# A quantised feed-forward block whose up projection is made three times and read from PSUM

### What does this kernel compute?

```python
def _L0_ffn_ref(x, w_gate, w_up, w_down):        # x: 2048 rows x 128, I = 384
    x = act_qdq(x)                               # 16 bit: scale = max|x| / 32767 over the whole tensor
    up = act_qdq(x @ lpbq_dequant(w_up).T)
    gate = act_qdq(x @ lpbq_dequant(w_gate).T)
    sig = fixed_qdq_u16(jax.nn.sigmoid(gate))
    gate = act_qdq(gate * sig)
    o = act_qdq(gate * up)
    return o @ lpbq_dequant(w_down).T
...
x = x + tanh(g_xattn[0]) * xattn0(layernorm(x))
x = x + tanh(g_ffn[0]) * _L0_ffn_ref(layernorm(x))
x = x + tanh(g_xattn[1]) * xattn1(layernorm(x))  # causal
x = x + tanh(g_ffn[1]) * scan1(layernorm(x))
```

### What does the change do?

The gate maxima read the PSUM bank, and ScalarE's copy follows them. The up tiles are not stored in f32: they are made three times (t = 12 to 23 for the maximum, 24 to 35 for the size, 36 to 47 for the signed value), each read from PSUM. Parts 2 and 3 take the maximum of the gated product from sizes in one fused pass, and get their sign back later by a clip of the gate to -1..1 and a product with up. The last up tile follows the first down product; the fourth down product is made in three parts amid the score maxima of layer 1, and its residual is taken there too. Cut to its core (semaphore names, clears and some helpers left out):

```diff
@@ ScalarE
-                    for c in range(B):
-                        up_size(c)
-                    for c in range(B):
-                        product_size(c)
-                    up16(0)
-                    up16(1)
-                    product16(2)
-                    up16(2)
-                    product16(3)
-                    up16(3)
-                    product(1)
-                    product(2)
-                    product(3)
+                    gate16(1)
                     for c in range(B):
+                        if c in BY_SIZE:            # BY_SIZE = (2, 3)
+                            gate_size(c)
+                        sigmoid16(c)
+                    for t in range(24, 36):
+                        up_size(t)
+                    product_size(0)
+                    product_size(1)
+                    product_size(3)
+                    up(0)
+                    product16(1)
+                    up(1)
+                    for m in range(NF):
+                        product(0, slice(m, m + 1), m + 1)
+                    up(2)
+                    product(1, slice(0, NF), NF + 1)
+                    up(3)
                     copy_normed("pre", 1, 0)
                     copy_q(1, 0)
+                    product(2, slice(0, NF), 2 * NF + 1)
+                    product(3, slice(0, NF), 2 * NF + 2)
@@ TensorE
                         for b, u in units_at(layer, i, slot):
                             scores_for_top(layer, b, u)
+                            if (layer, i, b, u) == (1, -1, 0, 3):
+                                turn_normed("pre", 1, 1)
+                            if (layer, i, b) == (1, -1, 0) and u in LAST_DOWN_AT:   # (6, 8, 10)
+                                down(B - 1, LAST_DOWN_AT.index(u))
...
                         if t >= FRING:
-                            pe.wait_ge(fev, t - FRING + 1)
+                            bank_read(t - FRING if t < 46 else t - 5)
...
-                    for k in range(2, 4):
-                        global_top(k)
-                    pe.wait_ge(fev, 24)
-                    pe.wait_ge(o_r, 2)
-                    keep_warm(6)
+                    for t in range(13):
+                        linear(t)
+                    global_top(1)
+                    for t in range(13, 29):
+                        linear(t)
+                    global_top(2)
+                    for t in range(29, 34):
+                        linear(t)
+                    global_top(3)
+                    for t in range(34, 45):
+                        linear(t)
                     global_top(4)
-                    keep_warm(2)
-                    pe.wait_ge(sc_r, 5)
-                    keep_warm(4)
-                    for c in range(3):
-                        down(c)
+                    for t in range(45, 47):
+                        linear(t)
+                    down(0)
+                    linear(47)
+                    down(1)
                     turn_normed("pre", 1, 0)
                     project_q(1, 0)
-                    down(3)
-                    turn_normed("pre", 1, 1)
+                    down(2)
@@ VectorE
                 def absmax(t):
-                    dve.wait_ge(fev, t + 1)
+                    dve.wait_ge(fmm, t + 1)
...
+                def gated_size(c):
+                    dve.tensor_tensor_reduce(out=flat(gf, c), in0=flat(gabs, c - BY_SIZE[0]), in1=flat(s16, c), scale=1.0,
+                                             scalar=0.0, op0=ALU.mult, op1=ALU.max,
+                                             accum_out=amax[:, 3, c:c + 1]).then_inc(am_r, 1)
+                def signs(c):
+                    dve.tensor_scalar(flat(sign, c - BY_SIZE[0]), flat(g16, c), -1.0, 1.0, ALU.max, ALU.min).then_inc(sign_r, 1)
+                def signed_up(c):
+                    dve.tensor_tensor(sg, up16(c).rearrange("p m t -> p (m t)"), sg, ALU.mult).then_inc(us_r, 1)
...
-                gated(2)
+                gated_max(1)
                 whole_top(2)
                 scale_of(2)
-                gated_max(2)
-                gated(3)
-                gated_max(3)
+                for c in BY_SIZE:
+                    gated_size(c)
                 part_max(3, B)
+                signs(2)
                 whole_top(3)
                 scale_of(3)
+                product_size(2)
+                factor(1, 1.0, sc[:, 3, 1:2], sc[:, 2, 1:2])
+                outer(2)
+                outer(0)
+                outer(1)
+                outer(3)
+                part_max(4, B)
                 product16(0)
-                for c in range(B):
-                    outer(c)
-                part_max(4, B)
-                product16(1)
                 whole_top(4)
                 scale_of(4)
-                last16(0)
-                dve.tensor_scalar(flat(gf, 0), flat(n2abs, 0), sc[:, 4, 1:2], None, ALU.mult).then_inc(xod_r, 1)
+                for m in range(NF):
+                    last16(0, slice(m, m + 1))
                 last16(1)
-                last16(2)
                 ffn_residual(0)
                 norm_stats("pre", 1, 0)
-                last16(3)
+                signed_up(2)
+                signs(3)
                 norm("pre", 1, 0)
+                for m in range(NF):
+                    last16(2, slice(m, m + 1))
                 ffn_residual(1)
+                q_low(1, 0)
                 norm_stats("pre", 1, 1)
+                signed_up(3)
+                last16(3)
                 ffn_residual(2)
-                q_low(1, 0)
-                norm("pre", 1, 1)
-                ffn_residual(3)
```

More of the change, by code:

```diff
@@ L45 @@
 FRING = SRING + MRING + 2
+BY_SIZE = (2, 3)
+LAST_DOWN_AT = (6, 8, 10)
 WQ, WV, WO = 0, 1, 2
@@ L305, in program, with n2abs, up16 @@
             u16 = sb_here("u16", [P, B, NF, T], I16)
-            uf = sb_here("uf", [P, B, NF, T])
+            uabs = sb_here("uabs", [P, B, NF, T], I16)
+            gabs = sb_here("gabs", [P, len(BY_SIZE), NF, T], I16)
+            sign = sb_here("sign", [P, len(BY_SIZE), NF, T], I16)
             gf = sb_here("gf", [P, B, NF, T])
             g16 = sb_here("g16", [P, B, NF, T], I16)
-            uabs = front[:, :].bitcast(I16).rearrange("p (b m t) -> p b m t", b=B, m=NF)
-            n2abs = s16[:, :, :, :].rearrange("p b m t -> p (b m t)").bitcast(I16).rearrange("p (b m t) -> p b m t", b=B, m=NF)
+            s16i = s16[:, :, :, :].rearrange("p b m t -> p (b m t)").bitcast(I16).rearrange("p (b m t) -> p b m t", b=B, m=NF)
+            def n2abs(c):
+                return gabs[:, c - BY_SIZE[0], :, :] if c in BY_SIZE else s16i[:, c, :, :]
+            def up16(c):
+                return u16[:, c, :, :] if c < B - 1 else g16[:, BY_SIZE[0], :, :]
         score = [bank(f"score{n}") for n in range(SRING)]
@@ L316, in program, with up_bank @@
         fbank = top[1:] + pv + score + top[:1]
+        def up_bank(t):
+            return fbank[t % FRING] if t < 43 else (fbank[1], fbank[2], fbank[3], fbank[6], fbank[0])[t - 43]
         ybank = score + pv
@@ L359, in program @@
         am_r, fam_r, amx_r, sc_r = sem("am_r"), sem("fam_r"), sem("amx_r"), sem("sc_r")
-        xq_r, g16_r, th_r, g2_r, n2_r, u16_r, o_r, n3_r, xo_r = (
-            sem(n) for n in ("xq_r", "g16_r", "th_r", "g2_r", "n2_r", "u16_r", "o_r", "n3_r", "xo_r"))
+        xq_r, g16_r, g16a_r, th_r, g2_r, n2_r, u16_r, o_r, n3_r, xo_r = (
+            sem(n) for n in ("xq_r", "g16_r", "g16a_r", "th_r", "g2_r", "n2_r", "u16_r", "o_r", "n3_r", "xo_r"))
         n16_r, smax_r = sem("n16_r"), sem("smax_r")
-        s16_r, n2a_r = sem("s16_r"), sem("n2a_r")
-        xod_r = sem("xod_r")
-        uabs_r, n2abs_r = sem("uabs_r"), sem("n2abs_r")
+        s16_r = sem("s16_r")
+        gabs_r, uabs_r, n2abs_r, n2d_r, n2a_r, sign_r, us_r = (
+            sem(n) for n in ("gabs_r", "uabs_r", "n2abs_r", "n2d_r", "n2a_r", "sign_r", "us_r"))
         dmm, x2_r = sem("dmm"), sem("x2_r")
@@ L493, in clear_early @@
             def clear_early():
-                pool.wait_ge(fmm, 24)
-                pool.wait_ge(o_r, B)
+                pool.wait_ge(fmm, 4 * 12)
+                pool.wait_ge(n3_r, NF)
                 pool.memset(Q4[1][:, :, :].bitcast(F32), 0.0).then_inc(q4_clear, 1)
+                pool.memset(Q4[2][:, :, :].bitcast(F32), 0.0).then_inc(q4_clear, 1)
             def clear_late():
[L501 to L504, removed]
+                pool.wait_ge(n3_r, NF + 1)
+                pool.wait_ge(us_r, 1)
                 pool.memset(Kd[2][:, :, :, :].bitcast(F32), 0.0).then_inc(kd_clear, 1)
                 normed("pre", 1, 2)
+                pool.wait_ge(dmm, B)
                 pool.memset(Q4[0][:, :, :].bitcast(F32), 0.0).then_inc(q4_clear, 1)
-                pool.wait_ge(dmm, B)
                 pool.memset(Kd[0][:, :, :, :].bitcast(F32), 0.0).then_inc(kd_clear, 1)
@@ L827, in evacuate, with gate16, gate_size @@
                     def evacuate(t):
-                        act.wait_ge(fmm, t + 1)
```

(172 more changed lines are left out.)

2 lines of the change are left out of this document (removed).

### What does the profiler show before the change?

One profiled execution on the slowest core, in us unless ns is written; L12 is line 12 of the kernel. 1 busy time (PEld: TensorE's weight loads), 2 busy tenths in 40 slices (PEclk: granted clock), 3 DMA queues, 4 the chain that ended last, 5 costly groups with the idle time before them and its releaser, 6 DMA issues. The chain is left out here.

```text
span 336.7 us, 4468 instructions
## 1 busy us (share of the span) xinstructions
PE 277.1 (82%) x1424; PEld 162.4 (48%) x1424; DVE 252.7 (75%) x538; ACT 192.0 (57%) x303; POOL 136.9 (41%) x274
## 2 busy tenths in 40 slices
PE   0979899799999779983007888989989998999994
PEld 0648555465534255331006776764655654444462
DVE  5599877888987288899989977987697792442834
ACT  1583366566466656679589731537566557664232
POOL 6768893760040311860002059922286307141100
PEclk9999999999999999998555999999999999999999
DMA  7840100020000000000000002220002000000004
GB/s 209 298 170 20 71 32 10 0 101 10 1 10 1 0 2 0 1 0 0 1 0 0 2 0 93 95 101 2 10 0 101 10 0 10 1 1 2 0 1 125
DMA packets 9687, 12.55 MB, mean 37 GB/s; under 512 B 896, under 2 KB 5376, under 8 KB 9664
## 3 DMA queue, kind: packets, MB, share of 16 engines
q1 hardware_dynamic: 9232, 11.80, 9.9%
q10 hardware_dynamic: 432, 0.47, 0.7%
HBM read 4.27 MB, written 1.05 MB: 16 GB/s over the span
## 5 line engine op out<-in xcount | busy, mean ns | idle before, releaser
L1333 DVE TENSOR_REDUCE sb_nm<-ps_top 128x3 f32<-128x462 f32 (+2 forms) x168 | 96.8, 627 | 22.2 <-PE ps_top L953 12.4
L772 ACT ACTIVATE sb_pr<-ps_score 128x512 f32<-128x512 f32 (+1 forms) x148 | 81.9, 583 | 55.1 <-PE ps_score L985 45.9
L953 PE MATMUL ps_top<-sb_Kd,sb_Q 128*128 128x462 f32 (+3 forms) x240 | 69.7, 345 | 3.6 <-DVE sb_nm L1333 1.4
L985 PE MATMUL ps_score<-sb_Q,sb_Kd 128*128 128x512 f32 x119 | 54.8, 471 | 1.3 <-ACT sb_pr L772 1.0
L953 PEld LDWEIGHTS ps_top<-sb_Kd,sb_Q 128*128 128x128 f32 x240 | 43.3, 189 | 15.7 <-DVE sb_nm L1333 9.2
L985 PEld LDWEIGHTS ps_score<-sb_Q,sb_Kd 128*128 128x128 f32 x119 | 22.2, 188 | 32.0 <-ACT sb_pr L772 26.7
L626 POOL TENSOR_SCALAR sb_var<-sb_mv 128x4 f32<-128x4 f32 x16 | 4.7, 291 | 80.6 <-DVE sb_mv L1296 80.1
L1017 PE MATMUL ps_pv<-sb_pr,sb_V 128*32 128x512 f32 x256 | 34.1, 605 | 0.0
L620 POOL TENSOR_SCALAR_AFFINE_SELECT sb_pr<-sb_pr 128x512 f32<-128x512 f32 x16 | 10.6, 660 | 44.4 <-ACT sb_pr L772 44.4
L643 POOL TENSOR_SCALAR sb_xn<-sb_xr,sb_nmean,sb_rstd 128x128 f32<-128x128 f32 x44 | 19.4, 453 | 1.2
L1353 DVE STREAM_TRANSPOSE sb_oq<-ps_pv 128x512 f32<-128x512 f32 x16 | 10.8, 701 | 11.7 <-PE ps_pv L1017 11.6
(11 more groups left out here) (180 smaller groups left out, 563.2 us busy)
## 6 DMA issues: line engine op xcount, KB each, us to landing
sb_Q<-sb_qh SPq DMA_DIRECT2D x16, 256.0 KB, 2.3
sb_Q<-sb_ql SPq DMA_DIRECT2D x8, 256.0 KB, 3.0
sb_xr<-x SPq DMA_DIRECT2D x4, 256.0 KB, 7.2
out<-sb_xr SPq DMA_DIRECT2D x4, 256.0 KB, 2.5
sb_wsb<-w SPq DMA_DIRECT2D x1, 704.0 KB, 8.4
sb_wf<-wffn SPq DMA_DIRECT2D x1, 576.0 KB, 7.9
sb_wkr<-wkr SPq DMA_DIRECT2D x2, 256.0 KB, 7.1
sb_Q<-sb_nmT SPq DMA_DIRECT2D x16, 32.0 KB
```

Of the source, the lines that this page charges most:

```text
L772: act.activation(pr[:, k % PRING, q0:T], score_bank(B * layer + b, t)[:, q0:T], ACT.Exp, scale=SCALE).then_inc(exp_r, 1)
L953: ins = pe.matmul(cols[:, c0:c1, :], Q4[n % 3][:, g, P * qt:P * qt + P], Kd[n % 3][:, g, j:j + c1 - c0, 0:keys], start=True, stop=not mask ...
L985: ins = pe.matmul(ps[:, :], Kd[n % 3][:, g, j, 0:P], Q4[n % 3][:, g, :], start=True, stop=True, skip_group_check=True)
L1333: dve.tensor_reduce(nm[:, :, :].rearrange("p t h -> p (t h)")[:, f0:f0 + heads], top[k % MRING][:, 0:keys * heads].rearrange("p (h k) -> p ...
```

### How fast was the old version?

| | |
|---|---|
| timed, median of 3 | 338.63 us |
| profiled execution | 338.71 us, span 336.7 us |
| busy, share of the span | PE 82%, DVE 75%, ACT 57%, POOL 41% |
| mean granted TensorE clock | 0.957 |

### What was expected?

VectorE was taken to bound the quantised block, 98% busy from 150 to 170 us. Net 5.5 - 0.75 - 1, about 4 us off, gave 334.7 us, range 331.5 to 338.2.

### Did it help?

About level: a run takes 0.35% less time than it did.

The changed kernel takes 338.08 us (median of nine executions, 336.44 to 339.99) against 338.88 us of the kernel before (nine, 338.58 to 340.25). The ratio on record is 0.9965, with an interval of 0.9949 to 0.9982: faster by a third of one per cent, or 1.2 us (the two medians alone differ by 0.8 us), where the forecast was 334.7 us. The profiled execution is the changed kernel's fastest: 336.44 us, span 334.5 us, granted clock 0.985 (before 0.957).

What follows compares the result with a forecast made beforehand.

Steps and rivals of the forecast that it cites:

- the 24 new products would do the fillers' work too: TensorE, quantised block: busy 4 us of 20, so 24 more products of 0.86 us fit and also replace the fillers.
- the vector work would hardly shrink and the gain lie in waits: VectorE, quantised block: new list sums to about 56 us, as before; the gain comes from waits.
- the waits would give some 5.5 us: Ahead of layer 1's maxima: 5.5 us gained, before taking off 0.75 and 1 us behind their start.
- The products of the gate and their maxima: VectorE, two parts: a product and a maximum of 1.75 us each become one pass like 1.76, 3.5 us off.
- the forecast's list: VectorE's new work: fused passes, sign clips, signed products, up maxima from PSUM; about 56 us in sum, as before.
- The danger: TensorE near 160 us, waiting for scale 2: half clock costs up to 12 us, giving 341 us; slower had chance 0.09.
- The low price: Clock drop near 160 us: likely under 3 us, since 12 fillers ran in 5.46 us as the clock came back.
- scale 5 would be ready at 179 to 181 us instead of 185.7: Quantised block: scale 5 comes at 179 to 181 us instead of 185.7.
- the 1.26 us of waiting there: VectorE's gap ahead of the first normalisation, behind other engines: 1.26 us, among gaps of about 6 us.
- the maxima of layer 1 would start at 199 to 201 us instead of 205.5: Start of layer 1's score maxima: 199 to 201 us instead of 205.5.
- about 1.75 us would be lost behind that start: Amid layer 1's maxima: last residual 0.75 us, plus about 1 us starving from the fourth down product and a transposition.

### Why was the prediction wrong?

The forecast was 334.7 us, in a range of 331.5 to 338.2, with 0.85 on faster. The direction came true (ratio 0.9965, interval 0.9949 to 0.9982), and the median of 338.08 us lies just inside the upper end of the range. But the gain is about 1.2 us by the ratio instead of 4, because TensorE's clock fell to half ahead of the third down product; with the clock held there, the kernel took 334.92 us. Two steps failed, the clock and the account of where the gain would come from.

- **That the 24 new products would do the fillers' work too, which is to keep TensorE busy and its clock up: this step failed, and it is the main cause.** It is true only as far as the up products reach. After the second down product TensorE had 2.2 us of work in 8.1 us, while normalisation, transposition, projection and ScalarE's copies followed each other. The granted clock fell to 0.50 there (1.2 GHz), and the third down product took 4.62 us in one trace and 5.49 in another, for 2.94 at full clock. With twelve filler products (small ones that nobody reads) in that stretch and nothing else edited, the clock stayed at full speed and the kernel took 334.92 us, against 337.76 for the unedited one beside it. These 2.84 us are as much as was missing from the gain. The Trainium skill, on its page "TensorE: Matmul & The Clock Gate", section "What's actually happening", says that "the default state is throttled, and activity releases the throttle". By that rule the traces agree: the clock fell after idle time, and stayed up with fillers. The forecast asked after the clock only in the old idle stretch.
- **That the vector work would hardly shrink and the gain lie in waits: this failed too.** From the moment scale 1 is ready to the first maximum of layer 1, VectorE was busy for 55.4 us before and 51.3 after; its idle time was 6.5 us both times, and 4.5 with the fillers. So the forecast's premise that the waits would give some 5.5 us did not hold. Of the 4.1 us of work, 1.4 only moved out of this stretch, and 2.7 are gone. The products of the gate and their maxima went from 14.0 to 10.6 us, as the forecast had it. Left out of the forecast's list were a conversion of 1.02 us (of the first part's signed product to f32) that went to ScalarE, and the passes that had run slower before: a conversion of 1.02 us had taken 2.65 where GpSimd cleared a buffer, and two together 2.71 instead of 2.02.
- **The danger was named, but in the wrong place.** It was to be a drop of the clock near 160 us while TensorE waits for scale 2. That drop came (clock 0.50 from 158 to 160 us), and VectorE then waited 0.60 us for scale 2. From scale 1 to scale 2 took 18.2 us with the drop, and 17.5 in two traces of edited kernels in which it did not come. So it cost 0.7 us; up to 12 were feared, and under 3 thought likely. The clock was back by 162 us. The low price was estimated from fillers of the old kernel that took 5.46 us "as the clock came back"; in fact the clock was at half (0.50) throughout them, and the same twelve instructions took 2.76 us at full.
- **That scale 5 would be ready at 179 to 181 us instead of 185.7: it was better, 177.4.** No run takes the parts of the change one by one, so how much the maxima from PSUM, the up tiles made again and the fused passes each gave is open.
- **A term was missing for GpSimd ahead of the normalisation.** The forecast counted the 1.26 us of waiting there as before. But two clears of 1.8 us each now stood ahead of GpSimd's variance, and a clip of signs on VectorE that takes 0.55 us took 2.07 beside one. From the end of the statistics to the normalisation it took 2.97 us before and 4.08 after, and 2.57 with one clear moved back behind it. That move alone took the kernel to 335.44 us; added to fillers it took it from 334.9 to 333.4.
- **That the maxima of layer 1 would start at 199 to 201 us instead of 205.5: missed by a little.** They started at 201.2 and 202.5 us in two traces, and at 199.4 with the clock held. Before the change it was 205.98, so the forecast started half a microsecond too low.
- **That about 1.75 us would be lost behind that start (a residual of 0.75 and 1 of starving): too small by half a microsecond.** From the first maximum of the first batch to the end of its last took 12.68 us before and 14.93 after, so 2.25. The waits there were 1.78 us against 0.49, and the residual took 0.74. Still, the place is right: with the fourth down product put back in one piece ahead of the maxima the kernel took 337.95 us, no better.

With the clock held, the kernel took 334.92 us where the forecast said 334.7, but that is in part luck. At the first maximum the gain was then 6.5 us instead of 5.5, and only 1.9 of them were idle time of VectorE between scale 1 and that maximum; 4.2 were work that it no longer had there. Against that stood the half microsecond above and the missing term for the clears.

### What carries over to other kernels?

When a change pulls a serial chain of other engines together, look at what TensorE does during the chain in the new order, not where it idled in the old one, and price the first products behind a gap at half clock. If the old schedule had fillers, ask of every gap of some microseconds whether it still has them; here 12 small products, 5.7 us of TensorE time that was idle, gave back 2.8 us. When clears or other side work move earlier, look at which short operation on the critical chain now stands behind them on that engine. And to see whether a gain is in work or in waits, take the busy and the idle time of the engine that sets the pace between the same two events, before and after: here the idle time was the same 6.5 us.

### What was unexpected of the hardware?

The loss was not the same in each execution. Two traces of the changed kernel agree within 0.1 us up to the normalisation at 188.1 us, yet the clock came back around 198 us in one and after 200 in the other, and the spans are 334.5 and 336.1 us. With the gaps filled the spread of the times shrank from 4.6 us (twelve executions) to 1.3 (five). The Trainium skill, on the page "TensorE: Matmul & The Clock Gate", section "What's actually happening", says that the transition point varies between executions, by half a microsecond either way, since the monitor does not restart with the kernel. The two traces agree that it varies; here the return differs by more than 2 us.

A clip of 128x1536 int16 values on VectorE took 2.07 us while GpSimd cleared a buffer (184.67 to 186.48 us) and 0.55 us while it did not. A clip of the same shape at 165.18 us, with GpSimd idle, also took 0.55. The Trainium skill, on its page "SBUF — State Buffer", section "Who interferes with whom", tells that VectorE in a two-port mode and GpSimd contend for a shared port pair which the first holds for the whole instruction. The durations here look like that, though no trace shows the mode: the clip started 0.15 us after the clear and ended 0.41 us after it. The kernel before already had such a case, from which it could have been foreseen. Its two conversions of the same shape and types, the second beside a clear from 182.16 to 183.96 us, read:

```profile
173.45 1.02 DVE L1465 TENSOR_SCALAR sb_g<-sb_gf,sb_sc 128x1536 int16<-128x1536 f32 x1
182.12 2.65 DVE L1465 TENSOR_SCALAR sb_g<-sb_gf,sb_sc 128x1536 int16<-128x1536 f32 x1
```
